# Masked maxima of the two-block items on VectorE in place of mask matmuls on TensorE

## Chip, cores, metric

One core of a Trainium2 chip. The metric is the device time of one execution in microseconds (us); the kernel before has 743.13 us as the median of three runs.

## What is computed

A transformer block over x of 4 sequences x 1024 tokens x 128 channels: a layer norm, then the input plus causal attention plus a mixture of experts.

```python
xn = layernorm(x)
# attention: 16 heads of 8, rotary embedding on q and k
scores = einsum('bqhd,bkhd->bhqk', q, k) / sqrt(8)
scores = where(causal, -inf, scores)        # causal: key later than query
attn = softmax(scores); out = (attn @ v) @ Wo.T
# experts: 8 with 512 hidden units, the best 2 of each token by the router
y = relu(xn @ w1 + b1) @ w2 + b2
return x + out + sum(top_w * y[top_idx])
```

What the change touches is the row maximum of the masked scores, which the softmax subtracts.

## The kernel before

**Stages.** Layer norm, projections, rotary embedding and routing run first (to about 105 us). Then come 16 attention units, one for four heads of one sequence (4 sequences x 4 groups of heads), units 0 to 11, then all 72 expert tiles (449 to 590 us), then units 12 to 15 together with the gathering of the expert outputs, the division by the sums and the output projection. Every engine has its own program, written out for all units; they meet by counted semaphores.

**The softmax of a unit.** The scores with keys on the partitions (L1330) go through an exponential on ScalarE (L768) and are multiplied with the values (L1365), in 12 steps of 128 keys against 512 queries each (`attention_steps`: four for the first half of the queries, eight for the second). The causal part of these scores is cut out by GpSimd after the exponential (L670). The maximum to be subtracted is found ahead of that, from scores of its own with queries on the partitions (L1296), negated and put as two more rows beside q (L972, L976, turned on TensorE at L1319, copied at L992, stored by SyncE into the stack at L420), so that L1330 subtracts it while it multiplies.

**The items of a maximum.** The scores for the maximum are made in 20 items (`max_items`, NI = 20; MI = 21 counts the turned maximum too). `hp` is one of two pairs of heads, `g` one of the two heads of a pair, 64 rows of the array each. A piece is a triple of query block `qb` (128 queries), half `c` of the keys and place `a` of the result in `mx`. Items 0 and 1 hold two pieces, both diagonal, of 128 keys each, items 2 and 3 two of 256 keys; these are the two-block items. Items 4 to 7 hold one diagonal piece of 384 keys, 8 to 11 one of 512, 12 to 19 one of 512 that no mask touches. An item's scores lie in one of two pairs of PSUM banks (`ms`); TensorE makes item n once VectorE has read item n-2 (`scores_read`).

**Masks.** `hides(u, n)` says whether VectorE masks an item: before, for units above 0, the items of one piece on the diagonal (4 to 11). There `read_item` (L885) runs a tensor_tensor_reduce for each g: scores times -1 plus a triangle of large negative numbers in `later_s`, minimum along the row, result in `mx`, the masked scores into a spare buffer `hidden_scores`, a part of `q_high`. In the trace it is CUSTOM_DVE_ANT_0 with DVE_READ_ACCUMULATOR2_ANT behind it. For the other items one tensor_reduce (L893) takes the negated maximum of the whole item. Where VectorE doesn't mask a diagonal piece, TensorE adds the mask into the scores: `pick_b` times `hide_b`, two half blocks k for each g, for two-block items both pieces at once, so four matmuls (L1304); for the rest L1312.

**Order around the change.** Step j of unit u has scores for two steps ahead (`LEAD`), the items that the plan gives it, and the products of its own step, cut in two in steps 0, 1 and 4 to 9. The plan (`TILES_OF_STEP`, `plan_items`, FIRST = 8, TURN = 7) puts items 0 to 6 of unit u+2 into steps 8 to 11 of unit u (two, two, two, one) and items 7 to 19 of unit u+1 into its steps 0 to 6. In step 7 VectorE joins the maxima of unit u+1, TensorE turns them (L1319), VectorE copies them (L992), SyncE stores them; in step 10, where the first scores of unit u+1 are made, TensorE waits for these stores (`mrow_stored`). At steps 3 and 11 VectorE copies the finished heads out of PSUM ahead of its items (L998). For unit 1 two items are made and read ahead of unit 0 (`AT_START`) and the rest in steps 0 to 6 of unit 0. VectorE has further work in steps 7 and 9 of units 0 to 3 (`rank`) and in units 12 to 15 (`combine`, L1032).

Of the kernel before, what the change touches and what calls it, by code (L numbers as in the profile page):

```python
# [10 lines left out]
ALU = mybir.AluOpType  # L11
# [12 lines left out]
HALF = 512  # L24
CK = HALF // P
PARTS = 2
# [96 lines left out]
def block_program(nc, x, w_projs, router, w_experts, b2, rope_t, consts, masks, out,  # L123
                  parts_d, zero_rows_d, heads_d, slots_in_d, slots_out_d, sums_d):
    ctx = ExitStack()
    with ctx:
# [9 lines left out]
        ITEMS, STEPS = max_items(), attention_steps()  # L136
        NI, NS = len(ITEMS), len(STEPS)
        MI = NI + 1
# [63 lines left out]
        later_s = sb("later_s", [P, HALF], BF16)  # L202
# [18 lines left out]
        mx = [sb(f"mx{i}", [P, HG, 3, CK]) for i in range(2)]  # L221
# [5 lines left out]
        hidden_scores = [q_high[:].bitcast(BF16)[:, g * HALF:(g + 1) * HALF] for g in range(4)]  # L227
# [19 lines left out]
        ms = [pair[2], pair[3]]  # L247
# [18 lines left out]
        s = {n: sem(n) for n in names.split()}  # L266
# [66 lines left out]
                    [2, 1, 0, 0, 2, 2, 2, 2, 2, 2, 1, 1], [2, 1, 1, 1, 2, 2, 2, 2, 2, 1, 0, 0]]  # L333
        assert sum(map(sum, TRANSFERS)) == sum(map(sum, COMBINES)) == 2 * NT

        def hides(u, n):

            subs = ITEMS[n][1]
            return u > 0 and len(subs) == 1 and subs[0][0] // CK == subs[0][1]

        def share_of(table, r, i):

# [482 lines left out]
        def _(dve):  # L825
            v = nc.vector
# [48 lines left out]
            def read_item(u, r, n):  # L875
                hp, subs = ITEMS[n]
                qb, c, a = subs[0]
                w = piece_width(qb, c)
                dve.wait_ge(s["scores_made"], u * MI + n + 1)
                if hides(u, n):  # L880
                    if hides(u, n - 2) or u > 1:
                        earlier_read = u * MI + n - 2 if hides(u, n - 2) else (u - 1) * MI + n + 6
                        dve.wait_ge(s["scores_read"], earlier_read + 1)
                    for g in range(2):
                        last = v.tensor_tensor_reduce(  # L885
                            hidden_scores[n % 2 * 2 + g][:, 0:w], ms[(r * MI + n) % 2][:, g * HALF:g * HALF + w],
                            later_s[:, HALF - w:HALF], -1.0, 3e38, ALU.add, ALU.min,
                            mx[r % 2][:, 2 * hp + g, a, qb % CK:qb % CK + 1])
                    last.then_inc(s["scores_read"], 1)
                    return  # L890
                src = ms[(r * MI + n) % 2].rearrange("p (g k) -> p g k", g=2)[:, :, 0:len(subs) * w]
                to = mx[r % 2][:, 2 * hp:2 * hp + 2, a:a + len(subs), qb % CK]
                v.tensor_reduce(to, src.rearrange("p g (a k) -> p g a k", k=w), AX_X, ALU.max, negate=True  # L893
                                ).then_inc(s["scores_read"], 1)
# [268 lines left out]
            def rank(u, j):  # L1163
# [17 lines left out]
                if (u, j) == (3, TURN + 2):  # L1181
                    expert_ends()

            for n in range(AT_START):
                read_item(1, 1, n)
            all_units(dve, unit, None, experts)
# [21 lines left out]
        def _(pe):  # L1208
# [74 lines left out]
            def score_item(u, r, n):  # L1283


                hp, subs = ITEMS[n]
                at = ms[(r * MI + n) % 2]
                if not (isinstance(u, int) and u * MI + n < 2):
                    pe.wait_ge(s["scores_read"], u * MI + n - 1)
                both = len(subs) == 2 and all(qb // CK == c for qb, c, _ in subs)  # L1290
                for i, (qb, c, _) in enumerate(subs):
                    w = piece_width(qb, c)
                    diagonal = qb // CK == c and not hides(u, n)
                    for g in range(2):
                        col = g * HALF + i * w
                        last = mm(at[:, col:col + w], qstk[r][g][:, hp, qb * P:(qb + 1) * P],  # L1296
                                  kstk[r][g][:, hp, c * HALF:c * HALF + w], start=not both or i == 0,
                                  stop=not diagonal)
                    if both and i:
                        for k in range(2):  # L1300
                            for g in range(2):
                                to = at[:, g * HALF:g * HALF + 2 * w].rearrange("p (i k) -> p i k", i=2)
                                rows = slice(g * HALF_P, (g + 1) * HALF_P)
                                last = mm(to[:, :, w - P + k * HALF_P:w], pick_b[k][rows, :],  # L1304
                                          hide_b[k][rows, :].unsqueeze(1).broadcast_to([HALF_P, 2, P - k * HALF_P]),
                                          start=False, stop=k == 1)
                    elif diagonal and not both:
                        for k in range(2):
                            for g in range(2):
                                col = g * HALF + i * w + w - P + k * HALF_P  # L1310
                                rows = slice(g * HALF_P, (g + 1) * HALF_P)
                                last = mm(at[:, col:col + P - k * HALF_P], pick_b[k][rows, :], hide_b[k][rows, :],  # L1312
                                          start=False, stop=k == 1)
                last.then_inc(s["scores_made"], 1)
# [273 lines left out]
```

## Time and profile before

| | |
|---|---|
| runs | 738.12, 743.13, 749.78 us |
| profiled execution | 742.56 us, its span 740.8 us |
| TensorE matmul busy | 691.1 us (93%) |
| VectorE busy | 582.6 us (79%) |
| ScalarE busy | 443.9 us (60%) |
| granted TensorE clock, mean | 0.962 |

The span is the time from the first to the last instruction of the profiled execution, the rest of its time lies around it. PE is TensorE, PEld its weight loads, DVE VectorE, ACT ScalarE, POOL GpSimd, SP SyncE. Busy shares are means over stages that have different limits. The idle time of an engine is given with what ended it. The clock of TensorE is 1.00 where it is fully granted.

### The profile page before, as it was taken

To read this page: it belongs to the slowest core of one execution; us is meant where nothing else is said; L and a number is where in the kernel's file an instruction comes from. 1 tells how busy PE (TensorE), PEld (TensorE's weight loads), DVE (VectorE), ACT (ScalarE), POOL (GpSimd) and SP (SyncE) were. 2 spreads that over 40 slices of the span, in tenths; PEclk is the share of its full clock that TensorE was granted. 3 is DMA by queue.
4 is the path that set the end of the run, shared out by engine and by line. 5 is a ranking of instruction groups with operands and counts; after the bars stand their busy time and mean duration, and the time that the engine had idled before them with its cause. 6 is when DMAs were issued, how large, how long until landed. Compare 5 with 4: busy or idle time off the path is not lost. (4 is left out here: it accounts for less than half of the span.)

```text
span 740.8 us, 18461 instructions
## 1 busy us (share of the span) xinstructions
PE 691.1 (93%) x6054; PEld 396.1 (53%) x6054; DVE 582.6 (79%) x1338; ACT 443.9 (60%) x962; POOL 257.9 (35%) x308
## 2 busy tenths in 40 slices
PE   8799898999999999999999999999999998888897
PEld 3456343444444444444444447999999834343344
DVE  6956849999989889889889887666666689797454
ACT  3455025577676677677677677666676565545551
POOL 2556300313444344344334430000000057565851
PEclk9899879999999999999999999999999989888899
DMA  8499950145375255145134233222222451111655
GB/s 228 132 231 233 243 108 15 30 72 101 72 131 107 65 104 82 35 67 83 36 65 83 40 72 96 73 68 69 69 67 71 122 86 46 39 31 41 151 130 152
DMA packets 64621, 69.36 MB, mean 94 GB/s; under 512 B 9934, under 2 KB 52430, under 8 KB 64490
## 3 DMA queue, kind: packets, MB, share of 16 engines
q1 hardware_dynamic: 60394, 60.07, 37.0%
q0 software_dynamic: 4096, 8.40, 4.7%
q8 instruction: 40, 0.66, 0.4%
q14 instruction: 27, 0.22, 0.1%
q10 hardware_dynamic: 64, 0.02, 0.0%
HBM read 41.11 MB, written 26.67 MB: 91 GB/s over the span
## 5 line engine op out<-in xcount | busy, mean ns | idle before, releaser
L768 ACT ACTIVATE probs<-bank 128x512 f32<-128x512 f32 (+2 forms) x640 | 314.4, 555 | 197.1 <-PE bank L1330 172.8
L893 DVE TENSOR_REDUCE mx<-bank 128x2 f32<-128x1024 f32 (+2 forms) x200 | 221.1, 1131 | 50.8 <-PE bank L1304 35.1
L1330 PE MATMUL bank<-stack 64*128 64x512 f32 (+3 forms) x768 | 195.0, 436 | 17.9 <-ACT probs L768 10.1
L670 POOL TENSOR_SCALAR_AFFINE_SELECT probs<-probs 128x512 f32<-128x512 f32 x128 | 83.0, 649 | 343.7 <-ACT probs L768 342.7
L1365 PE MATMUL bank<-probs,vst 128*32 128x256 f32 (+2 forms) x2560 | 195.6, 380 | 2.2 <-DVE xnT L998 1.5
L1330 PEld LDWEIGHTS bank<-stack 64*128 64x128 f32 x768 | 89.8, 188 | 145.2 <-ACT probs L768 69.9
L1296 PE MATMUL bank<-stack 64*128 64x512 f32 (+3 forms) x768 | 150.6, 385 | 5.6 <-DVE mx L885 3.8
L885 DVE CUSTOM_DVE_ANT_0 q_high<-bank,later_s 128x384 bf16<-128x384 f32 (+1 forms) x240 | 134.4, 619 | 2.7 <-PE bank L1296 1.8
L1296 PEld LDWEIGHTS bank<-stack 64*128 64x128 f32 x768 | 77.1, 192 | 41.2 <-DVE mx L885 16.4
L1365 PEld LDWEIGHTS bank<-probs,vst 128*32 128x32 f32 x2560 | 52.1, 109 | 85.1 <-issue 66.9
L641 POOL DMA_INDIRECT slots_in_d<-xn_all,slot x64 | 62.1, 970 | 60.1 <-ACT probs L768 56.2
L1414 PE MATMUL bank<-tiles_s,staged 128*128 128x128 f32 x576 | 76.7, 276 | 0.4 <-ACT tiles_s L772 0.4
L1432 PE MATMUL bank<-staged,q_high 128*128 128x128 f32 x576 | 76.2, 275 | 0.5 <-DVE k_high L1065 0.5
L653 POOL DMA_INDIRECT k_high<-slots_out_d,slot x64 | 62.8, 982 | 32.2 <-ACT probs L768 18.4
L1414 PEld LDWEIGHTS bank<-tiles_s,staged 128*128 128x128 f32 x576 | 70.1, 192 | 0.7 <-ACT tiles_s L772 0.6
L1432 PEld LDWEIGHTS bank<-staged,q_high 128*128 128x128 f32 x576 | 70.0, 192 | 0.7 <-issue 0.6
L782 ACT COPY staged<-early 128x516 f32 x72 | 44.8, 622 | 42.5 <-DVE q_high L1074 41.0
L1074 DVE TENSOR_SCALAR q_high<-bank,staged 128x128 f32<-128x128 f32 x144 | 43.9, 346 | 19.3 <-PE bank L1414 15.9
L793 ACT ACTIVATE q_high<-bank,staged 128x128 f32<-128x128 f32 x144 | 44.6, 360 | 1.2 <-PE bank L1432 1.1
L1065 DVE COPY k_high<-bank 128x128 f32<-128x128 f32 x72 | 21.0, 291 | 27.7 <-PE bank L1432 27.7
L1032 DVE SCALAR_TENSOR_TENSOR xn_all<-k_high,share,xn_all 128x128 f32<-128x128 f32 x64 | 22.5, 384 | 15.3 <-DMA k_high<-slots_out_d,slot 14.7
L1214 PE MATMUL bank<-ones_b 128*128 128x512 bf16 x112 | 33.0, 433 | 1.1 <-POOL ones_b L589 1.1
(138 smaller groups left out, 477.6 us busy)
## 6 DMA issues: line engine op xcount, KB each, us to landing
stack<-parts_d SPq DMA_DIRECT2D x96, 128.0 KB
slots_in_d<-const_s SPq DMA_DIRECT2D x4, 1152.0 KB, 10.3
tiles_s<-slots_in_d SPq DMA_DIRECT2D x72, 64.0 KB, 1.8
slots_out_d<-k_high SPq DMA_DIRECT2D x72, 64.0 KB, 1.6
early<-in_w_experts SPq DMA_DIRECT2D x8, 514.0 KB
stack<-parts_d SPq DMA_DIRECT2D x64, 64.0 KB
parts_d<-probs SPq DMA_DIRECT2D x8, 512.0 KB, 6.1
heads_d<-xnT SPq DMA_DIRECT2D x124, 18.0 KB
```

What stands on the lines that cost most here:

```text
L641: pool.indirect_dma_start(out=slots_in_d, out_offset=bass.IndirectOffsetOnAxis(ap=slot[:, k2, t:t + 1], axis=0), in_=xn_all[:, t, :], in_o ...
L653: pool.indirect_dma_start(out=got[n % GOT], out_offset=None, in_=slots_out_d, in_offset=bass.IndirectOffsetOnAxis(ap=slot[:, k2, t:t + 1], ...
L670: pool.affine_select(out=t, in_=t, compare_op=ALU.is_ge, fill=0.0, base=0, pattern=[[0, HG], [1, P]], channel_multiplier=-1).then_inc(s["d ...
L768: nc.scalar.activation(to, src, ACT.Exp, scale=SCALE).then_inc(s["probs_made"], 1)
L782: nc.scalar.copy(w_s[r % 2][:, 0:F + FC], early[:, bass.ds(e * WIDE, F + FC)]).then_inc(s["w1_staged"], 1)
L885: last = v.tensor_tensor_reduce(hidden_scores[n % 2 * 2 + g][:, 0:w], ms[(r * MI + n) % 2][:, g * HALF:g * HALF + w], later_s[:, HALF - w: ...
L893: v.tensor_reduce(to, src.rearrange("p g (a k) -> p g a k", k=w), AX_X, ALU.max, negate=True).then_inc(s["scores_read"], 1)
L1296: last = mm(at[:, col:col + w], qstk[r][g][:, hp, qb * P:(qb + 1) * P], kstk[r][g][:, hp, c * HALF:c * HALF + w], start=not both or i == 0 ...
L1330: made = mm(st_of(u, n, i)[:, col:col + HALF - q0], kstk[r][g][:, hp, kb * P:(kb + 1) * P], qstk[r][g][:, hp, c * HALF + q0:(c + 1) * HALF ...
L1365: last = mm(pv[32 * h:32 * h + 32, begin:end], vst[r % 2][:, kb, h, :], probs[n % 3][:, h, begin:end], start=kb == 0 and begin == 0, stop= ...
L1414: last = mm(at[:, col:col + P], w_s[r % 2][:, f * P:(f + 1) * P], xtT[r % 2], start=True, stop=True)
L1432: last = mm(pv[:, 0:C], hid[r % 2][:, f * P:(f + 1) * P], w_s[r % 2][:, F + FC + f * C:F + FC + (f + 1) * C], start=f == 0, stop=f == FC - 1)
```

## The change

VectorE masks all twelve diagonal items of a unit above 0. A two-block item is read by four masked minimums, one for each piece and g, in place of one reduction, and its four mask matmuls on TensorE fall away; the second piece's scores start their own accumulation. The spare buffers are waited for two items back, or the items of the unit before. Two waits are put ahead of the first reads, for the stores of what lies in `q_high` and for the triangle.

```diff
--- before.py
+++ after.py
@@ -333,10 +333,11 @@
                     [2, 1, 0, 0, 2, 2, 2, 2, 2, 2, 1, 1], [2, 1, 1, 1, 2, 2, 2, 2, 2, 1, 0, 0]]
         assert sum(map(sum, TRANSFERS)) == sum(map(sum, COMBINES)) == 2 * NT
 
+        MASKED = sum(subs[0][0] // CK == subs[0][1] for _, subs in ITEMS)
+
         def hides(u, n):
 
-            subs = ITEMS[n][1]
-            return u > 0 and len(subs) == 1 and subs[0][0] // CK == subs[0][1]
+            return u > 0 and ITEMS[n][1][0][0] // CK == ITEMS[n][1][0][1]
 
         def share_of(table, r, i):
 
@@ -878,14 +879,16 @@
                 w = piece_width(qb, c)
                 dve.wait_ge(s["scores_made"], u * MI + n + 1)
                 if hides(u, n):
-                    if hides(u, n - 2) or u > 1:
-                        earlier_read = u * MI + n - 2 if hides(u, n - 2) else (u - 1) * MI + n + 6
+                    if n >= 2 or u > 1:
+                        earlier_read = u * MI + n - 2 if n >= 2 else (u - 1) * MI + MASKED + n - 2
                         dve.wait_ge(s["scores_read"], earlier_read + 1)
-                    for g in range(2):
-                        last = v.tensor_tensor_reduce(
-                            hidden_scores[n % 2 * 2 + g][:, 0:w], ms[(r * MI + n) % 2][:, g * HALF:g * HALF + w],
-                            later_s[:, HALF - w:HALF], -1.0, 3e38, ALU.add, ALU.min,
-                            mx[r % 2][:, 2 * hp + g, a, qb % CK:qb % CK + 1])
+                    for i, (qb, c, a) in enumerate(subs):
+                        for g in range(2):
+                            last = v.tensor_tensor_reduce(
+                                hidden_scores[n % 2 * 2 + g][:, i * w:(i + 1) * w],
+                                ms[(r * MI + n) % 2][:, g * HALF + i * w:g * HALF + (i + 1) * w],
+                                later_s[:, HALF - w:HALF], -1.0, 3e38, ALU.add, ALU.min,
+                                mx[r % 2][:, 2 * hp + g, a, qb % CK:qb % CK + 1])
                     last.then_inc(s["scores_read"], 1)
                     return
                 src = ms[(r * MI + n) % 2].rearrange("p (g k) -> p g k", g=2)[:, :, 0:len(subs) * w]
@@ -1181,6 +1184,8 @@
                 if (u, j) == (3, TURN + 2):
                     expert_ends()
 
+            dve.wait_ge(parts_written[0][0], 16 * PARTS * 2)
+            dve.wait_ge(s["later_ready"], 1)
             for n in range(AT_START):
                 read_item(1, 1, n)
             all_units(dve, unit, None, experts)
@@ -1287,7 +1292,7 @@
                 at = ms[(r * MI + n) % 2]
                 if not (isinstance(u, int) and u * MI + n < 2):
                     pe.wait_ge(s["scores_read"], u * MI + n - 1)
-                both = len(subs) == 2 and all(qb // CK == c for qb, c, _ in subs)
+                both = len(subs) == 2 and all(qb // CK == c for qb, c, _ in subs) and not hides(u, n)
                 for i, (qb, c, _) in enumerate(subs):
                     w = piece_width(qb, c)
                     diagonal = qb // CK == c and not hides(u, n)
```

## Rows read from the trace of the kernel before

**Rows 1.** Windows of two stretches: us, busy PE PEld DVE ACT POOL, PEclk, DMA, GB/s.
```profile
104.60:449.60 345.00, 329.51 (x3314) 149.48 (x3313) 307.00 (x663) 239.49 (x489) 129.33 (x174) 1.00 0.40 70
...
590.40:740.80 150.40, 129.64 (x1071) 60.49 (x1071) 105.13 (x222) 75.06 (x152) 83.43 (x97) 0.88 0.36 87
```

**Rows 2.** Windows, the seven plain units 246.38 to 439.47 us: sum and mean.
```profile
sum 193.09, PE 187.39 PEld 85.13 DVE 171.60 ACT 137.09 POOL 80.44; mean PE 26.77 PEld 12.16 DVE 24.51 ACT 19.58 POOL 11.49
```

**Rows 3.** Timeline of PE, 301 to 310 and 334 us: start, us, line, count, idle before.
```profile
301.25 0.33 PE L1319 MATMUL bank<-const_s,mneg 128*128 128x128 f32 x1 [0.31 <-DVE mneg L976]
...
302.60 0.34 PE L1304 MATMUL bank<-masks_b 64*128 64x256 bf16 x4
302.87 0.64 PE L1365 MATMUL bank<-probs,vst 128*32 128x256 f32 x8
...
304.83 0.45 PE L1296 MATMUL bank<-stack 64*128 64x256 f32 x4
305.12 0.34 PE L1304 MATMUL bank<-masks_b 64*128 64x256 bf16 x4
...
306.93 0.50 PE L1330 MATMUL bank<-stack 64*128 64x512 f32 x2
...
309.29 0.44 PE L1330 MATMUL bank<-stack 64*128 64x384 f32 x1 [0.19 <-ACT probs L768]
...
334.51 0.50 PE L1330 MATMUL bank<-stack 64*128 64x512 f32 x2
```

**Rows 4.** Timeline of DVE, steps 8 to 11 of one unit.
```profile
302.98 0.69 DVE L893 TENSOR_REDUCE mx<-bank 128x4 f32<-128x512 f32 x1 [1.08 <-PE bank L1304]
304.10 0.69 DVE L893 TENSOR_REDUCE mx<-bank 128x4 f32<-128x512 f32 x1 [0.42 <-PE bank L1304]
305.50 2.36 DVE L893 TENSOR_REDUCE mx<-bank 128x4 f32<-128x1024 f32 x2 [0.71 <-PE bank L1304]
307.77 0.55 DVE L885 CUSTOM_DVE_ANT_0 q_high<-bank,later_s 128x384 bf16<-128x384 f32 x1
...
308.25 0.55 DVE L885 CUSTOM_DVE_ANT_0 q_high<-bank,later_s 128x384 bf16<-128x384 f32 x1
...
310.15 0.69 DVE L998 COPY xnT<-bank 128x512 f32<-128x512 f32 x1 [0.23 <-PE bank L1365]
```

**Rows 5.** Timeline of DVE, end of the next unit's steps 3 to 7.
```profile
319.38 8.38 DVE L893 TENSOR_REDUCE mx<-bank 128x2 f32<-128x1024 f32 x7
...
329.20 0.28 DVE L992 COPY mrow<-bank 64x128 f32<-64x128 f32 x1 [0.42 <-PE bank L1319]
```

**Rows 6.** Timeline of DVE, steps 8 and 9 of units 0 and 1.
```profile
136.82 2.36 DVE L893 TENSOR_REDUCE mx<-bank 128x4 f32<-128x1024 f32 x2 [0.34 <-PE bank L1304]
...
162.95 0.69 DVE L893 TENSOR_REDUCE mx<-bank 128x4 f32<-128x512 f32 x1
...
165.41 2.36 DVE L893 TENSOR_REDUCE mx<-bank 128x4 f32<-128x1024 f32 x2 [0.71 <-PE bank L1304]
```

**Rows 7.** Timeline of DVE, steps 8 and 9 of units 12 and 13.
```profile
615.12 1.29 DVE L893 TENSOR_REDUCE mx<-bank 128x4 f32<-128x512 f32 x2 [1.13 <-PE bank L1304]
...
618.72 1.23 DVE L893 TENSOR_REDUCE mx<-bank 128x4 f32<-128x1024 f32 x1 [0.21 <-PE bank L1304]
...
650.41 1.29 DVE L893 TENSOR_REDUCE mx<-bank 128x4 f32<-128x512 f32 x2 [1.25 <-PE bank L1304]
```

**Rows 8.** Timeline of SP, the rows of the maximum in two units.
```profile
301.93 2.41 SPq L420 DMA_DIRECT2D stack<-mrow  x4
...
329.51 3.31 SPq L420 DMA_DIRECT2D stack<-mrow  x4
```

**Rows 9.** Groups by line and form: busy us, mean ns | idle before and releasers.
```profile
L885 DVE CUSTOM_DVE_ANT_0 q_high<-bank,later_s 128x512 bf16<-128x512 f32 x120 | 75.0, 686 | 0.8 <-PE bank L1296 0.8
...
L885 DVE CUSTOM_DVE_ANT_0 q_high<-bank,later_s 128x384 bf16<-128x384 f32 x120 | 60.3, 552 | 1.9 <-PE bank L1296 1.1 <-DVE slot L1135 0.3
...
L885 DVE DVE_READ_ACCUMULATOR2_ANT mx<- 128x1 f32 x240 | 19.8, 83 | 0.0
...
L972 DVE CAST mneg<-mx 128x16 fp32r<-128x16 f32 x32 | 4.4, 182 | 0.5
```

## The prediction

> **What bounds the kernel now.** I read the stretches first. The attention units 0 to 11 take 104.6 to 449.6 us and the last four 590.4 to 740.8; TensorE is busy in 330 of the 345 us of the first part at a granted clock of 1.00, VectorE in 307 [rows 1]. The experts between them hold no maximum items and stay out. The seven plain units 4 to 10 last 193.09 us together, 27.58 each, with TensorE at 26.8 and VectorE at 24.5 in each [rows 2]: by shares TensorE is the bound and VectorE has 3 us to spare. Where these 3 us lie decides this case, so I read the timelines of both engines through one unit.
>
> They lie almost wholly in steps 8 and 9, where the two-block items 0 to 3 stand: VectorE idles 1.08, 0.42 and 0.71 us ahead of their reductions, each time until the masks of L1304 are through [rows 4]. Behind them it has small gaps up to the copy at L998 and then none: the items that follow run in close order up to seven reductions in 8.38 us, then the joined maximum goes to TensorE (L1319) and back [rows 5]. So a unit is a ring with two halves: in steps 8 and 9 TensorE sets the pace, from item 4 to the end VectorE follows without a pause, and TensorE waits for it 0.31 us at L1319 [rows 3]. A saving on TensorE in the first half is worth what VectorE doesn't give back.
>
> **What goes.** In each item four mask matmuls. From the first of them to the products behind (L1365) it is 302.60 to 302.87 [rows 3]; the other three are alike (0.27, 0.27, 0.26), 1.07 us per unit. The items belong to units 1 to 15; those of unit u stand in steps 8 and 9 of unit u-2, which makes 14 such places (units 0 to 13), and the items of unit 1 stand ahead of and at the start of unit 0.
>
> **What comes.** One reduction becomes four masked minimums with their accumulator reads. No 128- or 256-wide minimum is in the trace. The 512-wide takes 686 ns and the 384-wide 552 [rows 9], 134 ns per 128 columns; two 384-wide ones start 0.48 us apart (307.77, 308.25 [rows 4]), as the end of one and its accumulator read lie beside the next. Carried on: 0.34 us for 256 columns, 0.21 for 128. From below, a pair of 16-column casts at L972 costs 137 ns apiece (4.4 us over 32 [rows 9]); from above, a minimum can hardly cost more than the 0.48 of the 384-wide. I take the line through the two widths, because same operation, same operands; the nearer end is the lower one. Four cost 0.83 us (before: 0.69) and 1.38 us (before: 2.27 for two, 305.50 to 307.77). VectorE gains 2 x 0.14 + 2 x 0.24 = 0.77 us of work per unit.
>
> The Trainium skill speaks against this change here: "VectorE: DVE Perf Modes", section "The DRAIN you can't avoid", says that the next operation doesn't start until the pipe of the one before is empty, and advises fewer operations; its section "Side-by-side: where the cycles go" has some 150 cycles of start and 8 of fill per instruction. As an estimate from that page four minimums would cost 1.19 and 1.73 us, 0.09 us more for each minimum than my line. The trace so far disagrees in part: starts 0.48 us apart against 0.55 us of duration [rows 4].
>
> **A plain unit, step by step** (times of the unit around 301 us). Item 0 can be read 0.18 us earlier, at 302.80 (masks end that much behind their scores: 305.12 + 0.34 against 304.83 + 0.45 [rows 3]), until 303.63. Item 1: 304.10 less 0.27 and 0.17, 303.66 to 304.49. Item 2: 305.50 less 0.54 and 0.18, 304.78 to 306.16; VectorE was free by 304.49, so the first two cost nothing. Item 3 ends at 307.54, where 307.77 stood: 0.23 us won. From there VectorE is late, not TensorE: four 384-wide minimums of items 4 and 5 bring it to 309.46, where before two waits for TensorE had pushed the copy at L998 to 310.15 [rows 4]. So 0.69 us. All behind is VectorE's close order, and L1319 comes 0.69 earlier; TensorE, 1.07 ahead, then waits some 0.7 us there instead of 0.31. Inside, item 5's scores have to wait about 0.3 us for the read of item 3, but right behind them TensorE waits for ScalarE anyway (309.29, 0.19 idle [rows 3]), which started earlier too. That is the cover; if it failed, 0.3 us of the 0.69 would go.
>
> One more thing becomes late: the rows of the maximum. Step 10 begins (306.93 [rows 3]) with a wait for the DMAs that SyncE issues from 301.93 for 2.41 us [rows 8]. In the next unit these issues end at 332.82 [rows 8], and step 10 starts at 334.51 without waiting [rows 3], so the rows land at most 1.7 us behind the last issue, about 306.0. TensorE would now be there at 305.86: just in time. In two of the eight plain places the issues take 3.3 us as in the second row; there TensorE loses most of what it won, the copy at L998 waits for it again, and I put the gain at 0.3. Sum for units 4 to 11: 6 x 0.69 + 2 x 0.3 = 4.7 us.
>
> **The other places.** In units 1 to 3 the ranking of tokens fills VectorE's idle time: item 0 is read at 162.95 without idle time, only item 2 waited 0.71 [rows 6]. Then 162.95 + 1.66 = 164.61, item 2 from 164.69, both read by 167.45, where 165.41 + 2.27 = 167.68 was: 0.23 us, 0.7 for three. In unit 0 only 0.34 us of idle stands ahead of item 2 [rows 6], so the 0.28 of items 0 and 1 fit and the 0.48 of items 2 and 3 come on top; shorter scores at its start give some 0.2 back: 0.3 lost. In units 12 and 13 VectorE adds the expert outputs between the items and TensorE waits for it. The 1.13 and 1.25 us ahead of item 0 [rows 7] end 0.6 us later than the masks do, so they don't shrink by more than 0.2; the only other idle is 0.21 ahead of item 3. I charge 0.77 less 0.2 each: 1.1 lost, and the chain that ends last runs through VectorE here, so it counts in full.
>
> The two waits added ahead of the first reads cost nothing: by the views of these tiles the last of the stores waited for is issued at 59.3 us and the mask is written by 78.5, and the reads start at 101.9. Each item's wait for the buffer of item n-2 is a wait of VectorE for itself, one whole item back: nothing, and nothing stands behind it that could go first.
>
> Sum: -4.7 - 0.7 + 0.3 + 1.1 = -4.0 us. The profiled execution took 742.56 us (span 740.8), 0.6 below the median of the runs, 743.13. Forecast 738.6.
>
> **Rivals.** (1) The small minimums aren't on the line: if the accumulator read (83 ns) or a start-up of that size isn't hidden, each costs 0.08 more, 1.28 us per unit, of which only the 0.29 between items 1 and 2 is covered. Plain units then lose 0.30 each (2.4), units 1 to 3 1.05 each (3.2), unit 0 with its start 2.2, units 12 and 13 1.8 each (3.7): 742.56 + 11.5 = 754.1, slower. It decides from about 0.03 us per minimum on, where the plain units' gain is eaten by the rest. For it: no narrow one is in the trace; against it: 0.48 us starts at 0.55 us of duration. By the page's figures it would be about 756.
>
> (2) TensorE's time counts in full: 14 x 1.07 = 15.0 us, 727.6. For it: VectorE's 24.5 + 0.77 still fit into 26.5; against it: the idle time isn't where the work after item 3 is.
>
> (3) The rows of the maximum bind in every unit: landed no sooner than step 10 starts today, the copy at L998 stays at its place and the plain units win nothing: 742.56 - 0.7 + 0.3 + 1.1 = 743.3. For it: how close 306.0 and 305.86 are; against it: nothing waits there in the plain units now.
>
> **How the numbers follow.** Forecast 0.60, (1) 0.20, (2) 0.07, (3) 0.13. The runs of before spread from 738.1 to 749.8, so about 2 per cent, some 15 us, is what a measurement tells from no change; the forecast and (3) lie far inside. Faster by over 2 per cent needs (2) whole: 0.05. Slower by over 2 per cent needs rival (1) at 0.1 us per minimum or more: 0.06. Within: 0.89. The range takes the forecast with what the spread does to it, and (1) up to about 0.07 us per minimum: 730 to 752.
>
> **What would show it.** Right: starts of 128- and 256-wide minimums about 0.21 and 0.34 us apart; units 4 to 10 at 26.9 us instead of 27.58; no idle on VectorE between item 2 and L967; a longer wait of TensorE at L1319; units 12 and 13 not shorter. Wrong: starts 0.28 us apart or more (rival 1), units of 26.5 us (rival 2), TensorE waiting for stack<-mrow at step 10 in every unit (rival 3).

## Result and profile after

The changed kernel takes 751.44 us (median of 19 runs, 745.62 to 759.32) against 744.29 us for the kernel before (19 runs, 738.12 to 749.78): 1.0105 times the time, 95% interval 1.0079 to 1.0132, some 7.8 us longer. Here and below a ratio leaves out the runs that fell into a slower state of the chip, and a median does not. The forecast was 738.6. The profiled execution took 750.26 us (span 748.5, mean granted clock 0.951) against 742.56 (740.8, 0.962), and the 7.7 us between the spans is what the rows below divide up. In the kernel after, L887 is the masked minimum, L896 the plain reduction, L995 the copy of the turned maximum, L1301 the scores of an item, L1324 the turning, L1335 the scores of the softmax, L1370 the products, L421 the stores of the rows.

The minimums first. Timeline of VectorE in the kernel after, steps 8 to 11 of one plain unit, as [rows 4] for before:

```profile
307.36 0.29 DVE L887 CUSTOM_DVE_ANT_0 q_high<-bank,later_s 128x128 bf16<-128x128 f32 x1 [0.90 <-PE bank L1301]
307.57 0.08 DVE L887 DVE_READ_ACCUMULATOR2_ANT mx<- 128x1 f32 x1
307.57 0.29 DVE L887 CUSTOM_DVE_ANT_0 q_high<-bank,later_s 128x128 bf16<-128x128 f32 x1
...
309.52 0.42 DVE L887 CUSTOM_DVE_ANT_0 q_high<-bank,later_s 128x256 bf16<-128x256 f32 x1 [0.29 <-PE bank L1301]
309.87 0.08 DVE L887 DVE_READ_ACCUMULATOR2_ANT mx<- 128x1 f32 x1
309.87 0.42 DVE L887 CUSTOM_DVE_ANT_0 q_high<-bank,later_s 128x256 bf16<-128x256 f32 x1
...
315.30 0.69 DVE L1001 COPY xnT<-bank 128x512 f32<-128x512 f32 x1 [0.23 <-PE bank L1370]
```

The starts are 0.21 and 0.35 us apart: the next minimum begins before the one ahead of it has ended, and the accumulator read lies beside it. The groups by form, as [rows 9], say the same of all:

```profile
L887 DVE CUSTOM_DVE_ANT_0 q_high<-bank,later_s 128x256 bf16<-128x256 f32 x120 | 42.5, 419 | 10.4 <-PE bank L1301 10.4
L887 DVE DVE_READ_ACCUMULATOR2_ANT mx<- 128x1 f32 x480 | 39.8, 83 | 0.0
L887 DVE CUSTOM_DVE_ANT_0 q_high<-bank,later_s 128x128 bf16<-128x128 f32 x120 | 27.2, 287 | 9.9 <-PE bank L1301 9.5 <-DVE staged L1157 0.3
```

The price of a minimum is the predicted one; the loss is elsewhere. Windows of the seven plain units 4 to 10, each from copy to copy of the turned maximum, which is from step 7 of one unit to step 7 of the next (us, then busy PE, PEld, DVE, ACT, POOL, granted clock, DMA share, GB/s), beside [rows 2]:

```profile
252.32:279.29 26.97, 26.14 (x261) 11.88 (x263) 25.22 (x81) 19.59 (x41) 12.21 (x17) 1.00 0.44 85
279.29:306.18 26.89, 26.13 (x261) 11.90 (x264) 25.16 (x81) 19.54 (x41) 11.29 (x16) 1.00 0.36 66
306.18:334.35 28.17, 26.12 (x261) 11.75 (x263) 25.57 (x80) 19.61 (x41) 11.24 (x15) 1.00 0.36 60
334.35:362.34 27.99, 26.10 (x261) 11.72 (x261) 25.59 (x81) 19.58 (x41) 11.24 (x15) 1.00 0.36 61
362.34:390.18 27.84, 26.11 (x261) 11.74 (x264) 25.58 (x81) 19.61 (x41) 11.25 (x15) 1.00 0.37 61
390.18:417.10 26.92, 26.12 (x261) 11.92 (x263) 25.17 (x80) 19.57 (x41) 11.24 (x15) 1.00 0.34 63
417.10:444.28 27.18, 26.13 (x261) 11.73 (x264) 25.42 (x81) 19.61 (x41) 12.21 (x16) 1.00 0.39 65
sum 191.96, PE 182.85 PEld 82.65 DVE 177.69 ACT 137.10 POOL 80.67; mean PE 26.12 PEld 11.81 DVE 25.38 ACT 19.59 POOL 11.52
```

Three units have the predicted 26.9 us. Three are longer than before (27.58), with the same work on every engine. What they wait for stands in the timeline of TensorE, as [rows 3]:

```profile
305.81 0.33 PE L1324 MATMUL bank<-const_s,mneg 128*128 128x128 f32 x1 [0.32 <-DVE mneg L979]
...
312.07 0.50 PE L1335 MATMUL bank<-stack 64*128 64x512 f32 x2 [1.24 <-DMA stack<-mrow]
...
340.07 0.50 PE L1335 MATMUL bank<-stack 64*128 64x512 f32 x2 [1.08 <-DMA stack<-mrow]
...
367.91 0.50 PE L1335 MATMUL bank<-stack 64*128 64x512 f32 x2 [0.91 <-DMA stack<-mrow]
```

The rows of the maximum are late, in total 7.7 us in 9 waits over the whole program against 3.4 in 2 before (view of the waits: `PE bank L1335 <- DMA stack<-mrow`). The issue is longer in units 9 to 11 (3.04, 3.24 and 3.46 us), but that is not the cause everywhere: SyncE's timeline, as [rows 8], has the same issue time in unit 5, without the wait, and in unit 6, with it:

```profile
279.60 2.40 SPq L421 DMA_DIRECT2D stack<-mrow  x4
...
306.49 2.41 SPq L421 DMA_DIRECT2D stack<-mrow  x4
```

The DMA view of the two units (queue and kind, packets, MB, share) tells them apart. First 279.5 to 284.0 us, where nothing waits, then 309.9 to 310.2, among the stores of the unit that waits 1.24 us, then 310.8 to 311.2 in the same unit:

```profile
q0 software_dynamic: 32, 0.07, 3.7%
q1 hardware_dynamic: 128, 0.03, 3.5%
...
q8 instruction: 1, 0.02, 19.3%
...
q1 hardware_dynamic: 2, 0.00, 1.5%
```

One 16 KB transfer of instructions, in the queue that I take for TensorE's own: it has 40 such transfers before and 38 after. The trace shows the delay too. A row's store is 32 packets (four stores are the 128 in the first view). Of the last row's, 30 have started by 309.9; the instruction transfer starts at 310.0 and takes 0.93 us (19.3% of 16 engines over 0.3 us); the last two packets start when it ends. Units 7 and 8 show the same, with transfers of 1.29 and 1.02 us. There are some two such transfers per unit, and they drift slowly against the units. Where none starts in the 4 us behind the copy L995, the last row lands 4.0 us after it; in units 6 to 11 one starts 3.85, 3.36, 3.46, 2.01, 1.61 and 1.00 us after it, and the last row lands 5.86, 5.67, 5.53, 4.64, 4.71 and 5.06 after it, by the trace's landings. The kernel before has such units too (4.98 us in one of them), but its step 10 starts 5.3 us after the copy, so of units 0 to 11 only unit 1 waited (0.71 us); after the change it would start 4.6 after (279.29 to 283.88 in unit 5).

The other part lies ahead of the plain units. Windows of units 0 to 3 of the kernel after, with the granted clock as the third column from the end:

```profile
135.10:164.34 29.24, 26.74 (x261) 11.85 (x264) 28.34 (x91) 19.59 (x40) 6.01 (x9) 1.00 0.39 63
164.34:195.98 31.64, 30.49 (x261) 13.01 (x263) 27.68 (x87) 19.57 (x40) 11.72 (x15) 0.84 0.49 87
195.98:224.17 28.19, 26.67 (x261) 11.99 (x263) 27.43 (x86) 19.60 (x41) 12.22 (x17) 1.00 0.54 100
224.17:252.32 28.15, 26.66 (x261) 11.95 (x261) 26.73 (x84) 19.58 (x41) 12.83 (x17) 1.00 0.52 100
```

Before, they are 28.64, 28.44, 28.23 and 28.20 us at 1.00. In unit 1 the granted clock lies at its half level, 1.2 of 2.4 GHz, from 174.1 to 184.3 us. Places of the 7.7 us: start 0.5, unit -1 (the stretch up to the second copy, also with 3.4 us at half clock) 1.7, unit 0 0.6, unit 1 3.2, units 2 and 3 -0.1, units 4 to 10 -1.1 (forecast for these and unit 11: -4.7), unit 11 with the experts 0.8, units 12 and 13 0.8, the end 1.3.

### The profile page after: what moved, and what is told of

Its sections match the earlier page's. It is cut to its first block and busy times, and to the rows that moved or that the text cites. A ratio compares the mean times of both kernels' runs of the same rounds, so it can differ in the third digit from the quotient of the medians.

```text
span 748.5 us, 18457 instructions
## 1 busy us (share of the span) xinstructions
PE 690.8 (92%) x5814; PEld 395.8 (53%) x5814; DVE 595.2 (80%) x1758; ACT 443.6 (59%) x962; POOL 260.0 (35%) x308
## 5 line engine op out<-in xcount | busy, mean ns | idle before, releaser
L887 DVE CUSTOM_DVE_ANT_0 q_high<-bank,later_s 128x128 bf16<-128x128 f32 (+3 forms) x480 | 203.4, 486 | 25.6 <-PE bank L1301 24.4
L1335 PE MATMUL bank<-stack 64*128 64x512 f32 (+3 forms) x768 | 194.1, 439 | 22.5 <-ACT probs L769 12.1
L1370 PE MATMUL bank<-probs,vst 128*32 128x256 f32 (+2 forms) x2560 | 198.9, 386 | 2.0 <-issue 0.6
L896 DVE TENSOR_REDUCE mx<-bank 128x2 f32<-128x1024 f32 (+3 forms) x140 | 164.6, 1206 | 20.5 <-PE bank L1301 6.7
L1335 PEld LDWEIGHTS bank<-stack 64*128 64x128 f32 x768 | 89.9, 191 | 150.2 <-ACT probs L769 79.0
L1301 PE MATMUL bank<-stack 64*128 64x512 f32 (+3 forms) x768 | 151.3, 390 | 10.4 <-DVE mx L887 7.3
L1301 PEld LDWEIGHTS bank<-stack 64*128 64x128 f32 x768 | 75.9, 192 | 49.4 <-DVE mx L887 25.7
L1370 PEld LDWEIGHTS bank<-probs,vst 128*32 128x32 f32 x2560 | 52.6, 110 | 82.5 <-issue 58.5
L654 POOL DMA_INDIRECT k_high<-slots_out_d,slot x64 | 64.4, 1006 | 29.9 <-ACT probs L769 16.1
L887 DVE DVE_READ_ACCUMULATOR2_ANT mx<- 128x1 f32 x480 | 39.8, 83 | 0.0
## 6 DMA issues: line engine op xcount, KB each, us to landing
slots_in_d<-const_s SPq DMA_DIRECT2D x4, 1152.0 KB, 10.2
```

The costliest lines, as they stand in the source:

```text
L654: pool.indirect_dma_start(out=got[n % GOT], out_offset=None, in_=slots_out_d, in_offset=bass.IndirectOffsetOnAxis(ap=slot[:, k2, t:t + 1], ...
L887: last = v.tensor_tensor_reduce(hidden_scores[n % 2 * 2 + g][:, i * w:(i + 1) * w], ms[(r * MI + n) % 2][:, g * HALF + i * w:g * HALF + (i ...
L1335: made = mm(st_of(u, n, i)[:, col:col + HALF - q0], kstk[r][g][:, hp, kb * P:(kb + 1) * P], qstk[r][g][:, hp, c * HALF + q0:(c + 1) * HALF ...
L1370: last = mm(pv[32 * h:32 * h + 32, begin:end], vst[r % 2][:, kb, h, :], probs[n % 3][:, h, begin:end], start=kb == 0 and begin == 0, stop= ...
```

## Experiments

Theory R: the stores of the rows, just in time in a quiet unit, are late where an instruction transfer falls among them, and that eats the plain units' gain. Theory C: the half clock in the early units is the change's, and is the rest. Rivals: the gain of the plain units was never there (a VectorE bound), and the early half clock comes to every kernel by chance.

**The changed kernel as it is**, once more.

> The changed kernel once more, as it is, for a second profile. Theory R (rows of the maximum): in the first profile units 6 to 11 wait 0.2 to 1.2 us at step 10 for the stores of the maximum's rows, because a 16 KB instruction transfer lies among them; the instruction stream is the same, so the same units wait again, within 0.3 us. Theory C (clock): the half-clock stretches at 123 to 127 and 175 to 185 us follow TensorE's stalls at VectorE in units 0 and 1; if they hang on a threshold they can lie elsewhere or be missing this time, and units 0 and 1 then last 31.8 and 28.6 us as before the change instead of 33.6 and 31.6.

756.24 us. Units 6 to 8 and 10 are long again (27.8, 27.5, 33.2, 27.8 us), unit 8 also through 13.7 us at half clock behind its wait. In the early units the half clock has moved, to units 0 and 2: the late units belong to the program, the half clock's place to the execution.

**Instructions moved, work kept.** 65 warm-up matmuls cut into halves, the same columns in twice the instructions, so that the instruction transfers fall elsewhere (the diff is cut: the parameter `cut=1` of `keep_warm` and its second call, likewise with 2, are left out).

```diff
-                for _ in range(n):
-                    mm(bank[:, to, :], ones_b[:], ones_b[:].unsqueeze(1).broadcast_to([P, CK, P]), start=True, stop=True)
+                for i in range(n * cut):
+                    w = HALF // cut
+                    at = i % cut * w
+                    mm(bank[:, to, at:at + w], ones_b[:], ones_b[:].unsqueeze(1).broadcast_to([P, CK // cut, P]),
+                       start=True, stop=True)
...
-            keep_warm(WARM[0], 0)
+            keep_warm(WARM[0], 0, 2)
```

> The changed kernel with the 65 warming matmuls ahead of the units cut into 130 of half the width: the same columns, about 130 more TensorE instructions ahead of unit 0, so that the instruction transfers come about half an interval (6 us) earlier in every unit. Theory R: the late rows move from units 6 to 11 to units 1 to 4; units 6 to 10 last 26.9 us instead of 26.9 to 28.2, together 5 us less, and the total is 2 to 5 us below the changed kernel's. Theories C and V (work of VectorE): the same time as the changed kernel's, 751, and units 6 to 10 as they were.

743.3 us, 0.9938 of before (0.9903 to 0.9974), against 1.0105. The late landings (4.7 to 5.3 us) now stand in units 0 to 4, units 4 to 10 take 188.74 us in place of 191.96, and no maximum or softmax work was changed for that. The whole time fell by more than the rows explain: the waits for them went from 7.7 to 3.8 us, the profiled span from 748.5 to 741.0; the rest lies outside the plain units and was not separated.

**Rows stored by two DMAs of two rows each** in place of four of one, in the changed kernel and in the kernel before (cut: ScalarE's two stores for unit 0 become one, and the counts waited for are halved).

```diff
-                    for n in range(2):
-                        row = KROWS + n
-                        sp.dma_start(qstk[par][g][row:row + 1, :, :].bitcast(F32).rearrange(
-                            "o h (t q) -> o (h t) q", q=P),
-                            mrow[par % 2][(2 * g + n) * PAIRS * T:(2 * g + n + 1) * PAIRS * T, :]
-                            ).then_inc(mrow_stored[par % 2], 16)
+                    sp.dma_start(qstk[par][g][KROWS:KALL, :, :].bitcast(F32).rearrange(
+                        "n h (t q) -> n (h t) q", q=P),
+                        mrow[par % 2][2 * g * PAIRS * T:(2 * g + 2) * PAIRS * T, :]
+                        ).then_inc(mrow_stored[par % 2], 16)
```

> The changed kernel with the rows of the maximum stored by two DMAs of two rows each in place of four of one row. Theory R: the last issue starts 1.2 us earlier, the rows land 2.8 us after the copy at L995 instead of 4.0, and with an instruction transfer among them 4 to 4.7 instead of 4.7 to 5.9; step 10 waits 0.3 us at most, units 4 to 10 last 26.9 us each, and the total falls by 4 to 5 us to about 746. Theories C and V: no change, 751.

> The kernel before with the same two stores in place of four. Theory R: before the change step 10 came 1.07 us later and waited in unit 1 alone (0.7 us), so the gain is at most 0.7 us: 743 to 744, no difference that can be measured. If the rows mattered before as well, 2 us or more.

In the changed kernel the last row lands 3.2 to 3.3 us after the copy in every plain unit, also where a transfer stands among the stores, and units 4 to 10 take 188.41 us; the time is 747.88 us, 1.0008 of before (0.9970 to 1.0047). In the kernel before the same edit does nothing (1.0012, 0.9984 to 1.0040; units 4 to 10 193.24 us): there the rows had time. Timeline of SyncE and then of TensorE, changed kernel with two stores, one unit: the issues take half as long, and step 10 starts without a wait.

```profile
309.18 1.28 SPq L419 DMA_DIRECT2D stack<-mrow  x2
...
313.46 0.50 PE L1331 MATMUL bank<-stack 64*128 64x512 f32 x2
```

So the plain units' gain is there once the rows aren't late. It leaves the early units, where this profile had half clock too (units 0 and 2).

**The change in some units alone**, two stores throughout. The function `hides` names them, u being the unit of the items, which stand two units earlier.

```diff
         def hides(u, n):
 
-            return u > 0 and ITEMS[n][1][0][0] // CK == ITEMS[n][1][0][1]
+            subs = ITEMS[n][1]
+            return u > 0 and subs[0][0] // CK == subs[0][1] and (len(subs) == 1 or 6 <= u <= 13)
```

> The change for units 6 to 13 alone (its places are steps 8 and 9 of units 4 to 11), with the two larger stores of the rows; units 1 to 5, 14 and 15 as before the change. Theory R with C: units 4 to 10 last 26.9 us instead of 27.6, units 0 to 3 28.2 to 28.7 as before with no half clock in them, units 12 and 13 about 35 and 38; the total is 5 us below the kernel before, 739. If the loss came from VectorE's work in the plain units (V), they would stay at 27.5 or more and the total at 744.

> The change for units 6 to 15, with the two larger stores: as the run above, and the last two places (steps 8 and 9 of units 12 and 13) changed too. By the sum of the prediction the last two cost 1.1 us, so 740. If the last units lose more by the clock, 742 or above.

Items of units 6 to 13: 737.77 us, 0.9889 of before (0.9836 to 0.9942); units 4 to 10 at 188.42 us, units 1 to 3 at 28.2 to 28.4 with the clock at 1.00. Items of units 6 to 15 (bounds `6 <= u <= 15`): 740.8 us, 0.9955 (0.9925 to 0.9985), so the last two places may cost some 3 us by the medians; but a second comparison of units 6 to 13, below, gave 0.9947, so their cost stays open.

**What of the change does it.** Masks kept on TensorE beside VectorE's four minimums (only VectorE's added work is left of the change); and the mask left out of the two-block items' maxima altogether, with the one plain reduction (only TensorE's saved work is left). Both have two stores.

```diff
-                both = len(subs) == 2 and all(qb // CK == c for qb, c, _ in subs) and not hides(u, n)
+                both = len(subs) == 2 and all(qb // CK == c for qb, c, _ in subs)
...
-                    diagonal = qb // CK == c and not hides(u, n)
+                    diagonal = qb // CK == c and (both or not hides(u, n))
```

```diff
-                if hides(u, n):
+                if hides(u, n) and len(subs) == 1:
```

> The changed kernel with the two larger stores, and the mask matmuls of the two-block items put back on TensorE (masked twice, the same values): VectorE's added work without TensorE's saving. Theory C in the form that TensorE's waits for VectorE let the clock fall: as many half-clock stretches in units 0 to 3 as in the changed kernel, 10 to 20 us. In the form that the clock falls because the mask matmuls are gone: none there, as before the change. Units 4 to 10 at 27.6 us, the two waits ahead of items 4, 5 and the copy taking up the longer reads.

> The changed kernel with the two larger stores, but VectorE reads the two-block items of units above 0 by one reduction as before: neither engine masks them, their maxima run over hidden keys too. TensorE's saving without VectorE's work. Units 4 to 10 at 26.5 us, bound by TensorE; units 0 to 3 about 27.5. If the clock falls because the mask matmuls are gone, half-clock stretches in units 0 to 3 as in the changed kernel; if it falls by waits for VectorE, none, and the total is 14 us below the kernel before, 730.

750.24 us (1.0101, 1.0065 to 1.0138) and 735.98 us (0.9884, 0.9816 to 0.9951). The 750.24 us of the kernel with both masks and minimums do not come from the plain units: its units 0 to 3 take 29.23, 31.24, 28.76 and 28.69 us, with 6.8 us of half clock in unit 1 alone, against 28.67, 28.31, 28.24 and 28.21 in the kernel before with two stores. So in the early units VectorE's added work costs some 0.5 us per unit also at full clock. The sums over units 4 to 10 separate the two parts best, first with both the masks and the minimums, then with neither:

```profile
sum 193.20, PE 187.63 PEld 85.80 DVE 177.16 ACT 136.94 POOL 80.42; mean PE 187.63 PEld 85.80 DVE 177.16 ACT 136.94 POOL 80.42
```

```profile
sum 188.21, PE 182.60 PEld 82.28 DVE 171.19 ACT 137.04 POOL 80.62; mean PE 182.60 PEld 82.28 DVE 171.19 ACT 137.04 POOL 80.62
```

With the masks kept, the minimums cost nothing (193.20 against 193.24 for the kernel before with two stores); without the minimums, nothing is gained over the change (188.21 against 188.41). In a plain unit TensorE alone sets the length, and the mask matmuls are worth 4.99 us over seven units: 0.71 per unit, 0.18 per item. I had expected 26.5 us per unit without masks, and that failed. The timeline of TensorE without masks shows where the size came from:

```profile
305.92 0.34 PE L1297 MATMUL bank<-stack 64*128 64x128 f32 x4
306.19 0.64 PE L1366 MATMUL bank<-probs,vst 128*32 128x256 f32 x8
```

From an item's scores to the products it is 0.27 us here, and 0.45 with masks between them (302.42 to 302.87 before). The 0.27 of [rows 3] from mask to products was no saving of 0.27: without masks the products can't start 0.18 us behind the scores, as the masks did.

**Stores and units apart.** The change for units 6 to 13 with four stores, as before, and with two, in one comparison.

> The change for the items of units 6 to 13 alone, with the four stores of one row each as before: the clock's part of the loss is taken away, the late rows stay. Late rows and clock together: units 0 to 3 at 28.2 to 28.8 us without half-clock windows; among units 4 to 10 three or four above 27.2 us, with waits of TensorE for stack<-mrow at step 10, the rest 26.9; some 2 to 4 us above the same kernel with two stores, so 739 to 742 us. If the late rows explain nothing (the two stores helped in another way): all plain units at 26.9 us and the time of the kernel with two stores. If the early units' loss isn't the clock's: the time of the full change less 1 us, 750.

> The change for the items of units 6 to 13 with two stores of two rows each, once more beside the kernel with four stores. Units 4 to 10 at 26.9 to 27.0 us, units 0 to 3 at 28.2 to 28.7, no half-clock windows in them, 737 to 739 us. Were the first such result chance: above 742 us.

740.65 us (four runs, 733.4 to 745.42, too few to rank the two) and 738.7 us (0.9947, 0.9913 to 0.9982). My expectation for the four stores failed: no plain unit is long. The sum of units 4 to 10, and the start of step 10 in one of them (timeline of TensorE):

```profile
sum 188.44, PE 183.01 PEld 83.17 DVE 176.23 ACT 137.13 POOL 80.71; mean PE 183.01 PEld 83.17 DVE 176.23 ACT 137.13 POOL 80.71
```

```profile
305.44 0.49 PE L1336 MATMUL bank<-stack 64*128 64x512 f32 x2
```

Yet it fits theory R: with 80 more matmuls ahead (the masks of the items of units 1 to 5 are back, 16 in each) no transfer of TensorE's instructions starts in the 4 us behind any of the seven copies, the rows land 4.01 us after each, and step 10 starts 4.58 after this one (300.86 to 305.44). Four stores are in time in a quiet unit, and what decides is where the transfers fall. That also puts theory R's share in the profiled execution of the changed kernel at 191.96 less 188.44, 3.5 us in the plain units.

Unit 0 of both these kernels, where nothing was changed, had 6.8 and 10.2 us at half clock. So one part of theory C had to go: a stretch in unit -1 or 0 is no sign of the change. The next runs ask about units 1 to 3.

**The early items alone** (bounds `1 <= u <= 5`, then `3 <= u <= 13`), and the kernel before profiled again.

> The change for the items of units 1 to 5 alone (they stand around unit 0 and in units 0 to 3), with two stores of two rows. If the early masked minimums bring the half clock: half-clock windows in units 0 to 2, of 7 us or more in all, plain units at 27.6 us, and 5 to 8 us above the kernel before in the timed rounds, 748 to 751 us. If the half-clock stretches come to every kernel alike: units 1 to 3 at 28.2 or less, and 742 to 745 us, as before, since the prediction's terms for these units (0.3 and -0.7 us) nearly cancel.

> The change for the items of units 1 to 5 alone, a second profile: as in the first, half-clock windows in units 0 to 2 if the early minimums bring them, and none or one in unit 0 if they come by chance.

> The change for the items of units 3 to 13, two stores: without the items of units 1 and 2, which stand ahead of and in unit 0. If those of unit 0 bring the half clock: no such windows in units 1 and 2, and the time of the change in units 6 to 13 alone, 737 to 739 us. If the items of units 3 to 5 bring it: such windows in units 1 to 3 and 742 to 746 us.

> The kernel before, profiled once more. If half clock in the early units is of every kernel: again a chance of a stretch of 3 to 14 us in units -1 to 2. If it is the change's: at most one in unit -1 or 0, none in 1 to 3. The rows of the maximum: late landings in some units, a wait at step 10 in none or one of units 4 to 10.

Items of units 1 to 5 alone: 752.3 us, 1.0107 (1.0031 to 1.0183, four runs); in the second profile 745.51 us. Items of units 3 to 13: 744.33 us, 1.0013 (0.9971 to 1.0055), above the kernel with units 6 to 13 in both its comparisons (0.9889 and 0.9947). The kernel before: 746.46 us, with 17.1 us at half clock in unit 0 and none in units 1 to 3. Windows of units 0 to 3, first early items alone, then the kernel before again:

```profile
132.03:163.79 31.76, 29.44 (x261) 12.52 (x264) 28.96 (x90) 19.59 (x40) 5.99 (x9) 0.89 0.34 58
163.79:194.50 30.71, 29.24 (x261) 12.56 (x264) 27.63 (x86) 19.55 (x40) 11.71 (x15) 0.89 0.51 90
194.50:225.21 30.71, 29.38 (x261) 12.71 (x265) 28.05 (x87) 19.63 (x41) 12.24 (x17) 0.89 0.46 91
225.21:253.34 28.13, 26.60 (x261) 11.93 (x258) 26.72 (x84) 19.57 (x40) 12.83 (x17) 1.00 0.52 100
```

```profile
132.14:166.86 34.72, 33.88 (x277) 14.32 (x279) 28.39 (x63) 19.71 (x40) 5.97 (x9) 0.75 0.31 52
166.86:195.19 28.33, 27.05 (x277) 12.30 (x279) 26.12 (x59) 19.56 (x40) 11.69 (x15) 1.00 0.53 92
195.19:223.42 28.23, 27.05 (x277) 12.30 (x279) 26.07 (x59) 19.58 (x41) 12.23 (x17) 1.00 0.55 105
223.42:251.62 28.20, 27.03 (x277) 12.29 (x279) 25.82 (x55) 19.58 (x41) 12.78 (x17) 1.00 0.51 100
```

A unit with 6.8 us at half clock is 30.7 us long in place of 28.2; one without it is as long as before. Over all profiles: with minimums in the items of units 3 to 5, every one of eight has such a stretch in units 1 to 3 (3.4 to 13.7 us), ten stretches that all begin 9.6 to 11.2 us behind the unit's copy. The eight are the changed kernel twice, with moved instructions, with two stores, with masks kept, with units 3 to 13, and with the early items alone twice. Without these minimums, none of the profiles has one there.

**VectorE's time without the minimum.** The kernel before with two stores, one reduction in each of units 1 to 3 made twice.

```diff
+                if 3 <= u <= 5 and n == 0:
+                    dve.wait_ge(s["scores_read"], (u - 1) * MI + n + 10 + 1)
+                    v.tensor_reduce(hidden_scores[0][:, 0:2 * len(subs)].rearrange("p (g a) -> p g a", g=2),
+                                    src.rearrange("p g (a k) -> p g a k", k=w), AX_X, ALU.max, negate=True)
```

> The kernel before with two stores, and item 0 of units 3 to 5 read twice by the same reduction (the first result goes to a spare buffer and isn't used): 0.69 us more for VectorE in each of units 1 to 3, about the 0.77 that the masked minimums add there, no minimum, all mask matmuls. If VectorE's added time brings the half clock: such stretches in units 1 to 3, 7 us or more in all, and 747 to 751 us. If the minimums bring it: none there, these units 0.0 to 0.7 us longer, 744 to 747 us.

> The same kernel profiled once more. VectorE's added time: half-clock stretches in units 1 to 3 again. Minimums: none in units 1 to 3, at most one in unit -1 or 0.

744.54 us (0.9986, 0.9953 to 1.0019) and 744.03 us; units 1 to 3 at 28.2 to 28.3 us, none at half clock in either profile (these two make it none of ten). The added 0.69 us alone doesn't do it. But it stands ahead of an idle time, and TensorE doesn't notice it, whereas the change makes TensorE wait behind the minimums, so this run does not rule out VectorE's time as the link. Windows of the two us from 8 to 10 us behind the copy, units 1 and 2, first with the early items changed (just ahead of the half clock in both), then with units 6 to 13 changed:

```profile
171.79:173.79 2.00, 1.41 (x10) 0.69 (x9) 2.00 (x10) 1.72 (x5) 0.85 (x2) 1.00 0.04 8
202.50:204.50 2.00, 1.53 (x10) 0.82 (x9) 2.00 (x8) 1.84 (x5) 0.88 (x2) 1.00 0.04 8
```

```profile
171.05:173.05 2.00, 1.89 (x19) 1.19 (x18) 2.00 (x9) 1.84 (x6) 0.72 (x2) 1.00 0.00 0
199.36:201.36 2.00, 1.90 (x19) 1.20 (x18) 2.00 (x8) 1.84 (x6) 0.73 (x2) 1.00 0.00 0
```

With the minimums TensorE is busy 1.41 to 1.53 us of 2.00 there, in the kernel with units 6 to 13 1.89 to 1.90; in the changed kernel it is two waits for VectorE, in the timeline of TensorE:

```profile
172.89 0.45 PE L1301 MATMUL bank<-stack 64*128 64x384 f32 x2 [0.25 <-DVE mx L887]
...
173.84 0.53 PE L1301 MATMUL bank<-stack 64*128 64x384 f32 x2 [0.27 <-DVE mx L887]
```

That these waits bring the fall isn't shown: the same 1.5 us stands in units whose clock stayed at 1.00, and with the masks kept (1.81 us in unit 1), as with the moved instructions (1.87), the clock fell in unit 1 all the same, while it stayed at 1.00 in unit 1 of the kernel before, with the same 1.81 us. Settled, by eight profiles with it and ten without, is that the early items' minimums bring the half clock into units 1 to 3; by which step they do is open.

## Why the prediction was wrong

**The minimums** were right: 0.21 and 0.35 us apart, four in 0.85 and 1.38 us, against 0.83 and 1.38 predicted. With them the rival of the dear minimums falls, and its 754, though nearest to the time that came, was near for another reason. The Trainium skill's "VectorE: DVE Perf Modes", section "The DRAIN you can't avoid", has the next operation wait for the pipe of the one before, and says in the same paragraph that an operation that isn't held starts earlier. The trace shows the second, with 0.21 us between starts at 0.29 us of duration; the prediction had drawn on the first alone.

**The gain of a plain unit** was right in amount, 0.69 forecast and 0.66 measured over the seven quiet units (193.09 to 188.44), and wrong in its working, so that the agreement is luck. The term "1.07 us per unit" for TensorE was mis-sized, 0.71 by the sums with and without masks, since it read a distance between pipelined matmuls as a time that falls away. And the ring of two halves isn't there: VectorE gave nothing back, as the 193.20 us with masks and minimums show, and TensorE waits 0.32 us at L1324 where 0.7 was forecast. The mechanism of the second rival, TensorE's time in full, held in the plain units, at 0.71 in place of 1.07.

**The rows of the maximum** are the first step that failed. "Just in time" was right for a quiet unit, 4.0 us behind the copy against a step 10 at 4.6. But the two late places were read off SyncE's issue time (3.31 against 2.41 us), and that doesn't tell which rows are late: in unit 6 of the changed kernel the issues take 2.41 us and step 10 waits 1.24 us. What makes them late, the instruction transfer among the stores, moves with every matmul that a change removes, so the late units of before couldn't be carried over; TensorE came to wait in four of the seven plain units, and three of these lost more than the gain. The third rival named the mechanism, but binding in every unit; it bound in units 6, 7, 8, 10 and 11. It cost 3.5 us in the plain units. The Trainium skill's "Runtime: NRT & Kernel Launch", section "Instruction fetch mechanics", calls the cost of such a refill mostly hidden; the trace agrees for TensorE's own stream (with two stores, units 5 and 6, the second with such a transfer 3.3 us behind its copy, take 26.88 and 26.93 us), and disagrees for the stores beside it, 0.6 to 1.9 us late.

**The early units** are the second. The sum gave +0.3 for unit 0, which took 0.6, and -0.23 for each of units 1 to 3; where the clock stayed, units 2 and 3 gained 0.04 and 0.05, and unit 1 with its half clock cost 3.2. Clock was no term of the sum, since the profile of before shows 1.00 through units 0 to 11; that execution was one of the quiet ones, as nine of the ten profiles without early minimums have a stretch in unit -1 or 0. In the timed runs the early items cost 4.9 us (units 3 to 13 against 6 to 13: 1.0013 and 0.9947 of 744; 9.2 by the other comparison's 0.9889) or 7 (early items alone against none, 1.0107 and 1.0012), where the sum had 0.4 us of gain. Forecast (-4.0 us) and measurement (+7.8) are 11.8 us apart; the late rows of the plain units, 3.5, and the early items, 5.3 to 9.6, are 8.8 to 13.1 of them.

**Units 12 and 13** were not shorter, as predicted (0.8 us longer together against 1.1), and the first item there is waited for as long as before: 1.12 us against the 1.13 of [rows 7]. TensorE loses 0.49 and 0.47 us to late rows in these two units, where it lost none before, so the 0.8 holds some of theory R too. The 1.3 us at the end are not late rows: step 10 waits 1.89 us for them there, and waited 2.66 before; the granted clock of that stretch is 0.87 against 0.92. How much each part costs was not separated.

The version that beats both kernels is the change for the items of units 6 to 13 with the rows stored two by two: 737.77 and 738.7 us in two comparisons, 0.9889 and 0.9947 of before.

## What to carry to other kernels

Where TensorE is busy 97% of a stage, ask what the next matmul behind a removed one can start after: the saving is the shift of that start, less than the distance that the removed one shows. A transfer that lands just in time has to be judged by its late cases, and the transfers beside it, the instructions among them, move when instructions are removed; a shorter transfer (here two stores in place of four) is the safe half of such a change. And one profile at full clock doesn't show that a stage always runs at it: profile the kernel before twice, and apply a change unit by unit where VectorE is nearly full.

## What the runs showed of the hardware

- Four masked minimums of 128 or 256 columns run at 0.21 and 0.35 us from start to start, with their accumulator reads (83 ns) beside them.
- In units 6 to 11 of the changed kernel a 16 KB transfer of TensorE's instructions starts 1.0 to 3.9 us behind the copy that four small stores follow, and the last of them lands 0.6 to 1.9 us later than in units 0 to 5; in units 6 to 8 the last two of the last store's 32 packets start as the transfer ends; two stores of twice the size land 3.2 to 3.3 us behind the copy in every plain unit.
- The granted clock of TensorE fell to 1.2 of 2.4 GHz in units 1 to 3 for 3.4 to 10.2 us at a time, always 9.6 to 11.2 us behind the copy; TensorE had been busy 1.4 to 1.9 us of the two from 8 to 10 us behind it, as it was also where the clock stayed.
- Four mask matmuls that the trace shows 0.27 us long delayed the products by 0.18 us.
